# ScalarE's PSUM copy one run ahead of its SBUF copy, the large sum taken over inside the first run of a block, and block 0 split from run 11

### What is the reference?

```python
h = maximum(layernorm(x, eps=1e-05), 0.0)          # x: 8192 x 128, f32
out = x + (1.0 - 0.1) * (adj @ h) + 0.1 * L0_gnn_h # adj: 8192 x 8192, f32
```

### What does the change do?

In ScalarE's stream the copy to PSUM (`lead`) of run c + 1 now stands ahead of the copy to SBUF (`a1`) of run c, across blocks too. In VectorE's stream `add_large` now stands between `d` and `a2` of the first run of a block; it stood behind `a2`. FIRST goes from 10 to 11, so tiles 39 to 42 become early products and block 0 has one split run fewer; the parts of h of the last group (7) are made before the first run on all engines, not after two runs.

```diff
-FIRST = 10
+FIRST = 11
...
-            for g in range(GROUPS - 1):
+            for g in range(GROUPS):
                 scaled_cross_h(g)
             for c in range(FIRST, CHUNKS):
-                if c == FIRST + SLOTS:
-                    scaled_cross_h(GROUPS - 1)
                 trailing_parts(0, 0, c)
...
-            def whole_block(i, odd):
-
-                for c in range(CHUNKS):
-                    leading_part(i, odd, c)
-
-            for c in range(FIRST, CHUNKS):
-                if c == FIRST:
-                    act.wait_ge(h_ready, KT)
-                if c == FIRST + SLOTS:
-                    leading_h(GROUPS - 1)
-                leading_part(0, 0, c)
+            def whole_block(i, odd, first=0, last=False):
+
+                for c in range(first, CHUNKS):
+                    if c < CHUNKS - 1:
+                        leading_part(i, odd, c + 1)
+                    elif not last:
+                        leading_part(i + 1, 1 - odd, 0)
+                    a1_part(i, odd, c)
+
+            act.wait_ge(h_ready, KT)
+            leading_part(0, 0, FIRST)
+            whole_block(0, 0, FIRST)
...
+                if between is not None:
+                    between(i)
                 if c in COPIED:
...
-                    trailing_parts(i, odd, c)
+                    trailing_parts(i, odd, c, add_large if c == 0 else None)
                     if c == 0:
-                        add_large(i)
                         add_small(i)
...
+            trailing_h(GROUPS - 1)
+            cross_h(GROUPS - 1)
             for c in range(FIRST, CHUNKS):
-                if c == FIRST + SLOTS:
-                    trailing_h(GROUPS - 1)
-                    cross_h(GROUPS - 1)
                 trailing_parts(0, 0, c)
```

More of the change, by code:

```diff
@@ L451, in _ @@
                 normalise(g, TILES_G - 2, TILES_G)
-                if g < GROUPS - 1:
-                    leading_h(g)
+                leading_h(g)
             def leading_part(i, odd, c):
@@ L464, in leading_part, with a1_part @@
                 nc.scalar.activation(lead_of(s), adj_of(c), ACT.Copy, scale=BELOW).then_inc(lead_ready, 1)
+            def a1_part(i, odd, c):
+                s, n = slot(odd, c), chunk(i, c)
                 if reused(i, c):
@@ L485, in _ @@
                 whole_block(pair * 2 + 2, 0)
-            whole_block(BLOCKS - 1, 1)
+            whole_block(BLOCKS - 1, 1, last=True)
         @block.vector
@@ L571, in add_small, with trailing_parts @@
                                                ALU.mult, ALU.add).then_inc(out_ready, 1)
-            def trailing_parts(i, odd, c):
+            def trailing_parts(i, odd, c, between=None):
                 s, n = slot(odd, c), chunk(i, c)
```

### Where does the old version spend its time?

How to read it: one execution, slowest core, us unless ns; L and a number is a source line. 1 busy time by engine, 2 the same in 40 slices (tenths; PEclk the granted TensorE clock), 3 DMA queues, 4 the chain that set the end, 5 groups by cost and what they waited for, 6 DMA issues and landing times.

```text
span 788.2 us, 11221 instructions
## 1 busy us (share of the span) xinstructions
PE 770.6 (98%) x2926; PEld 543.0 (69%) x2926; DVE 725.5 (92%) x843; ACT 719.2 (91%) x606; POOL 664.6 (84%) x308
## 2 busy tenths in 40 slices
PE   9989999999999999999999999999999999999998
PEld 6546776767677776767767677676767767767675
DVE  6989999999999999999999999999998999999996
ACT  4888999999999999999999999999999999999995
POOL 0149898988989899898988989889898988989887
PEclk9999999999999999999999999999999999999999
DMA  9999899998989989899999989999899999989980
GB/s 359 418 419 346 328 410 347 382 380 338 398 323 417 371 350 391 326 415 364 363 380 338 404 317 419 349 367 392 325 419 367 359 384 330 411 324 410 376 340 27
DMA packets 45230, 285.40 MB, mean 362 GB/s; under 512 B 5152, under 2 KB 5152, under 8 KB 12448
## 3 DMA queue, kind: packets, MB, share of 16 engines
q1 hardware_dynamic: 45072, 285.23, 92.7%
q10 hardware_dynamic: 144, 0.00, 0.0%
HBM read 281.02 MB, written 4.19 MB: 362 GB/s over the span
## 4 chain that ended last, share of the span: by engine, by line
PE 61%; POOL 14%; issue 11%; DVE 8%; ACT 4%; DMA 0%; POOLq 0%; ACTq 0%; DVEq 0%
PE large L340 15%; PE small L366 15%; PE large L347 15%; PE small L357 15%; POOL a_sb L287 12%; ACT lead L464 3%; DVE d_sb L579 2%; DVE stats L496 1%; DVE a_sb L587 1%; POOL base_sb L290 1%; DVE base_sb L563 1%; DVE e_sb L557 1%; DVE h_sb L552 1%; POOL base_sb L294 1%; ACT a_sb L469 1%
## 5 line engine op out<-in xcount | busy, mean ns | idle before, releaser
L287 POOL TENSOR_TENSOR a_sb<-adj_sb,a_sb 128x1024 fp32r<-128x1024 f32 x262 | 627.6, 2406 | 76.0 <-ACT a_sb L469 72.6
L579 DVE SCALAR_TENSOR_TENSOR d_sb<-lead,adj_sb 128x1536 fp32r<-128x1536 f32 x262 | 459.2, 1753 | 47.8 <-ACT lead L464 47.8
L469 ACT ACTIVATE a_sb<-adj_sb 128x1536 fp32r<-128x1536 f32 (+1 forms) x262 | 342.1, 1306 | 45.4 <-PE small L357 40.0
L464 ACT ACTIVATE lead<-adj_sb 128x1536 fp32r<-128x1536 f32 x262 | 376.0, 1435 | 1.5 <-DVE a_sb L587 1.5
L347 PE MATMUL large<-d_sb,e_sb 128*128 128x512 f32 x786 | 306.0, 498 | 3.6 <-DVE d_sb L579 3.6
L347 PEld LDWEIGHTS large<-d_sb,e_sb 128*128 128x128 f32 x786 | 148.0, 189 | 117.8 <-issue 97.3
L366 PE MATMUL small<-a_sb,h_sb 128*128 128x512 f32 x786 | 224.2, 393 | 2.9 <-POOL a_sb L287 2.8
L357 PE MATMUL small<-a_sb,h_sb 128*128 128x512 f32 x786 | 223.1, 392 | 0.0
L340 PE MATMUL large<-adj_sb,plain_h 128*128 128x512 f32 x398 | 204.4, 595 | 6.0 <-DVE base_sb L563 6.0
L587 DVE TENSOR_TENSOR a_sb<-adj_sb,lead 128x512 fp32r<-128x512 f32 x262 | 177.5, 678 | 0.0
L366 PEld LDWEIGHTS small<-a_sb,h_sb 128*128 128x128 f32 x786 | 146.8, 188 | 41.1 <-issue 9.4
(11 more groups left out here) (30 smaller groups left out, 100.0 us busy)
## 6 DMA issues: line engine op xcount, KB each, us to landing
adj_sb<-adj_t SPq DMA_DIRECT2D x256, 1024.0 KB, 6.5
base_sb<-h_t SPq DMA_DIRECT2D x16, 256.0 KB, 5.6
xrow_sb<-x_t SPq DMA_DIRECT2D x16, 256.0 KB, 5.8
out_t<-out_sb SPq DMA_DIRECT2D x16, 256.0 KB, 5.6
x_sb<-x_t SPq DMA_DIRECT2D x7, 512.0 KB, 13.0
x_sb<-x_t SPq DMA_DIRECT2D x2, 256.0 KB, 3.1
touch<-adj_t ACTq DMA_DIRECT2D x1, 2.0 KB, 3.2
```

What stands on the lines that cost most here:

```text
L287: nc.gpsimd.tensor_tensor(a2_sb[:, s, 1:WIDE, :], adj_of(c, 1), a1_sb[:, s, 1:WIDE, :].bitcast(F32), ALU.subtract).then_inc(a2_pool, 1)
L464: nc.scalar.activation(lead_of(s), adj_of(c), ACT.Copy, scale=BELOW).then_inc(lead_ready, 1)
L469: nc.scalar.activation(a1_sb[:, s, t0:WIDE, :], adj_of(c, t0), ACT.Copy, scale=BELOW).then_inc(a1_ready, 1)
L579: nc.vector.scalar_tensor_tensor(d_sb[:, s, :, :], lead_of(s).bitcast(F32), 1.0 + 1.0 / HALF, adj_of(c), ALU.mult, ALU.subtract).then_inc( ...
```

### How long did it take before?

| | before |
|---|---|
| time, median of 3 | 791.69 us |
| time of the profiled execution | 790.78 us |
| its span | 788.2 us |
| busy: PE, DVE, ACT, POOL | 770.6, 725.5, 719.2, 664.6 us |
| DMA | 362 GB/s over the span; 371 GB/s from 350 to 452 us |
| granted TensorE clock (1.00 is full) | 0.89 from 50 to 60 us, 0.94 from 60 to 70 us, 1.00 in the other stretches read |
| PE line 340 waiting for DVE line 563 | 6.0 us in 15 waits |
| PE line 366 waiting for POOL line 287 | 2.8 us in 15 waits |
| ACT line 469 waiting for PE line 357 | 40.0 us in 77 waits |
| DVE line 579 waiting for ACT line 464 | 47.8 us in 77 waits |

### What did the forecast say?

The prediction took TensorE to bound the kernel and summed 791.7 - 3.3 (start, block 0) - 2.1 (gaps in the blocks) = 786.3 us, range 781.8 to 790.6.

### Faster or slower?

Change in run time: +2.1%.

The changed kernel takes 808.06 us (807.96 to 808.24, 4 runs), the kernel before 791.72 us on the same chip: a ratio of 1.0207, 95% interval 1.0189 to 1.0224. It is slower by 2.1%, outside the forecast range and on the other side.

A forecast was written before the change was run, and what follows sets the result against it.

The forecast's parts named there:

- TensorE bounds the kernel: Inside a block, TensorE's groups of three start 0.69 us apart nearly without a break; only its few gaps can be won.
- The gap of 0.56 us at each block boundary: Before a block's first plain product; taking the large sum ahead of a2 closes it 15 times, 8.4 us.
- The PSUM copy one run ahead: ScalarE's earlier copy to PSUM ends most of VectorE's waits, which lie off the path; no saving given.
- New gaps of about 0.75 us a block: In each block a2 comes about 0.3 us late in runs 1 and 4, a little in 13; 2 of 8.4 left.
- the gap read as 0.35 us: Second gap in each block, before the TensorE group at 396.21, which waits for GpSimd; about 0.35 us a block.
- Block 0 gets 3.3 us shorter: Block 0, net: waiting and slow groups go; early products and waits for GpSimd are added; about 3.3 us less.
- The gap of 2.52 us: Block 0, third split run: TensorE waits 2.52 us for d; goes, as last group's h is no longer made there.
- the terms for the start (4.3 - 0.55 - 0.7): Block 0: 4.3 us of wait and slow groups, less early products (3.5 added, 2.95 removed) and 0.7 waiting for GpSimd.
- 15 times 0.91 - 0.75: Each block: new gaps of about 0.75 us replace old gaps of 0.91 us; entered in the sum as 2.1 us.
- The stated way to be slower: a1 behind the copy makes GpSimd 0.6 us later a block, 9 us, near 795 us; slower by over 0.2%: chance 0.09.

The follow-up runs named there:

- run 1: Not a follow-up kernel: the step numbered 1 of the 17 (0 to 16) in each block; it lost 0.0 us before the change, 0.60 us after.
- run 11: Not a follow-up kernel: the step numbered 11 of the 17 (0 to 16) in each block; its a1 started 5.59 us ahead of its group before, 4.82 after.
- run 13: Not a follow-up kernel: the step numbered 13 of the 17 (0 to 16) in each block; it lost 0.43 us before the change, 0.67 us after.

### Why was the prediction wrong?

The main cause of the outcome is ScalarE's new order: the copy to PSUM of the next run stands ahead of a1, the copy to SBUF of the present run. With it alone put back, and the earlier sum and the later start of the splitting kept, the kernel took 777.96 us instead of 808.06 (before the change: 791.9 us in the same comparison). The copy to PSUM for the next run can only start when VectorE's a2 of the run before the present one has read the PSUM slot. In 11 of the 17 runs of a block it now starts 0.03 us behind that a2 (median over blocks 2 to 14); before the change it started 0.55 us or more behind it (medians by run). So ScalarE stood waiting in this copy, 55.2 us in all, and a1 stood behind it and came about 1.4 us after VectorE's a2. In the runs where TensorE lost time (1, 3, 4, 9, 12 and 13) the slot that a1 writes had been free for 0.7 to 2.1 us when a1 started. GpSimd's a2 (its share of the second fp32r part, 2.4 us) follows a1, and TensorE follows GpSimd.

The Trainium skill, page "PSUM — Partial Sum Buffer", section "Engine vs sequencer instructions", states that the queues of ScalarE, VectorE and GpSimd are strictly first in, first out. The trace agrees: a1 never started less than 1.37 us behind the start of the copy ahead of it, so only when that copy, 1.45 us long, was nearly over (in run 1 of one block 1.39 us behind, 412.55 to 413.94).

Point by point:

- TensorE bounds the kernel: right. With ScalarE's order put back (777.96 us) it is 99% busy by the profile's page.
- The gap of 0.56 us at each block boundary closes when VectorE takes the large sum ahead of a2: right, 0.0 us is left. But under ScalarE's new order the sum's new place is not needed for it: with the sum put back behind a2 the gap stayed closed and the time was 808.28 us. Under the old order the earlier sum closes it: the period is 46.90 instead of 47.49 us, and in blocks 1 to 15 these two kernels differ in the sum's place alone. That is 0.59 us a block for the 0.56 forecast.
- The PSUM copy one run ahead ends most of VectorE's waits: half right. The 47.8 us of waits for the copy went, and 48.2 us of waits for TensorE's use of d came in 90 waits, about six runs a block. VectorE did run further ahead (d of run 11 started 6.33 us ahead of the run's last group, 4.95 before), as far as two slots of d let it. A copy started one run earlier needs a2 a run earlier, and this the two slots do not give.
- New gaps of about 0.75 us a block, 0.3 each in runs 1 and 4 and a little in run 13: this is the step that failed. The mechanism was named rightly (a1 behind a copy that waits), but its cost was mis-sized by a factor of three. The gaps measured 2.36 us a block, 1.6 us too much, or 24 us over 15 blocks. Run 4 was sized right (0.31 us), run 1 took twice its 0.3 (0.60 us), and runs 3 and 9 (0.31 us together) were not in the sum. The largest part is runs 12 and 13, with 1.15 us for "a little". There a1 of run 11 started 0.77 us later against its group than before, and GpSimd has to fit 0.62 and 1.30 us of work on base_sb between three a2. With this work cut to 8 of 512 columns, runs 12 and 13 lost 0.20 us and the kernel took 793.51 us. The forecast gave no duration for this work, though GpSimd already came late beside it in the kernel before (the gap read as 0.35 us, 0.43 by start times).
- Block 0 gets 3.3 us shorter by one split run less and by h's last parts being made earlier: right in kind, 1.5 us too much for the changed kernel. Its block 1 starts 1.83 us earlier, with the order put back 3.83 us earlier; 0.64 us of the difference between the two lies ahead of the first split run, and the other 1.36 us, inside block 0's split runs, go with the order. The gap of 2.52 us is gone, and so is the dip of the granted clock from 50 to 70 us (0.89 and 0.94 before, 1.00 after):

```profile
50.00:60.00 10.00, 8.94 (x31) 5.30 (x30) 10.00 (x11) 9.19 (x8) 7.09 (x4) 1.00 1.02 417
60.00:70.00 10.00, 9.39 (x36) 6.11 (x34) 7.38 (x8) 9.19 (x7) 9.84 (x6) 1.00 0.96 383
```

(stretch, us, busy time of PE, PEld, DVE, ACT and POOL, granted clock, DMA share, GB/s.)

- Two sums do not come out as written: the terms for the start (4.3 - 0.55 - 0.7) make 3.05 us where 3.3 was used, and 15 times 0.91 - 0.75 makes 2.4 us where 2.1 was used. The two slips cancel.
- The stated way to be slower, GpSimd late by 0.6 us more a block and the time near 795 us, named the mechanism; the measured excess was 2.36 - 0.75 = 1.6 us a block.

What stays open: whether a third slot of d would make the new order pay. It was not tried. The kernel with the old order, the earlier sum and the later FIRST (777.96 us) was the fastest of all that were run.

### What carries over to other kernels?

Moving an operation ahead of another on one engine also moves its wait ahead. Ask when the moved operation's input is there at its new place; if it waits there, all that stands behind it waits too, and what counts is whether the thing behind it feeds the longer chain (here a1, which still had 2.4 us of GpSimd before TensorE). Waits that are removed on an engine off the path need not be a gain (VectorE's 47.8 us for ScalarE went, 48.2 us for TensorE came). And when a chain loses slack, follow it through every extra piece of work that its engines have in later runs (here base_sb, behind a2 of runs 11 and 12), not only where the chain was disturbed.

### What did the hardware show that was not expected?

In block 0 of the kernel before, two VectorE operations with both inputs in SBUF took far longer than elsewhere while GpSimd was at work (start, us):

```profile
41.80 0.94 POOL L276 TENSOR_SCALAR e_sb<-e_sb 128x896 fp32r<-128x896 f32 x1 [4.47 <-DVE e_sb L557]
41.86 0.89 DVE L527 TENSOR_TENSOR square<-rough 128x8 f32<-128x8 f32 x1
...
51.64 2.40 POOL L287 TENSOR_TENSOR a_sb<-adj_sb,a_sb 128x1024 fp32r<-128x1024 f32 x1 [0.36 <-ACT a_sb L469]
...
52.99 2.00 DVE L552 SCALAR_TENSOR_TENSOR h_sb<-h_sb,early_h 128x896 fp32r<-128x896 f32 x1
```

The first took 0.89 us, for 0.15 us at 37.80, and ended with GpSimd's operation (42.75 and 42.74). It meets GpSimd's scaling of e_sb five times in that trace, takes 0.15 to 0.89 us, and ends 0.01 to 0.02 us behind it each time, as if it could not end before. The second took 2.00 us; GpSimd's a2 ended at 54.04, 0.95 us before its end. In the changed kernel the same operation, moved ahead of the first split run where GpSimd is idle, took 1.09 us. That fits the Trainium skill, page "SBUF — State Buffer", section "Who interferes with whom", by which a VectorE instruction with two SBUF inputs contends with a GpSimd instruction that reads SBUF. Some 0.9 us of the old gap of 2.52 us in block 0 thus came from where the last group's h was made. The d operation, with one input in PSUM, had a mean of 1753 ns before and 1754 ns after, beside a GpSimd that is nearly always at work.
